# W2's low parts move from VectorE to POOL in the half slots of a mixture-of-experts layer

### Which function is being tuned?

```python
logits = relu(xf @ Wr1 + br1) @ Wr2 + br2
tg, ti = top_k(softmax(logits), 2)
tg = softmax(tg / 2)
out = silu(xf @ Ws1 + bs1) @ Ws2 + bs2          # shared expert, 256 -> 1024 -> 256
for e in range(8):
    h = silu(xf @ We1[e] + be1[e]) @ We2[e] + be2[e]
    w = sum(tg * (ti == e), axis=-1)
    out = out + w[:, None] * h
h = layernorm(h + out)
```

### Which lines change?

In a half slot POOL subtracts W2's high part from W2, right behind its h_hi and ahead of the send of the unit two before; VectorE no longer does, and its four sums follow each other. In full slots and shared units all stays. The low parts that POOL makes are counted on a semaphore of their own, and whoever waited for low parts (the loads of W2, the second product) waits for the one of the version in question.

```diff
+    def by_pool(v):
+        return 1 <= v <= SLOTS and half(FIRST + v - 1)
+
+    def w2l_count(v):
+        return sum(1 for i in range(v + 1) if by_pool(i) == by_pool(v))
...
+        s_w2l_pool = sem("s_w2l_pool")
+
+        def wait_w2l(engine, v):
+            engine.wait_ge(s_w2l_pool if by_pool(v) else s_w2l, w2l_count(v))
...
             def load_w2(v, e):
                 if v == 1:
-                    sp.wait_ge(s_w2l, 1)
+                    wait_w2l(sp, 0)
                 elif v == 2:
                     sp.wait_ge(s_inverse, 1)
                 else:
-                    sp.wait_ge(s_w2l, v - 1)
+                    wait_w2l(sp, v - 2)
...
+            def w2l(v):
+                pool.wait_ge(s_w2h, v + 1)
+                pool.tensor_tensor(w2_lo[v % 2], raw2[raw_of(v)], w2_hi[v % 2].bitcast(F32), ALU.subtract
+                                   ).then_inc(s_w2l_pool, 1)
...
                 hi(u)
+                if half(u):
+                    w2l(version(u))
                 if u - 2 >= FIRST:
                     send(u - 2)
...
             def g2(u, tiles=None, last=False):
                 wpar, par = version(u) % 2, u % 2
-                pe.wait_ge(s_w2l, version(u) + 1)
+                wait_w2l(pe, version(u))
...
             def slot(u):
                 give(u - 2)
                 if half(u):
-                    sums(u, (0, 1))
-                w2l(version(u))
-                if half(u):
-                    sums(u, (2, 3))
+                    sums(u, (0, 1, 2, 3))
+                else:
+                    w2l(version(u))
                 h1l(u, 0)
```

More of the change, by code:

```diff
@@ L966, in _ @@
             sp.wait_ge(s_w1l, SLOTS + 2)
-            sp.wait_ge(s_w2l, SLOTS + 2)
+            wait_w2l(sp, SLOTS)
+            wait_w2l(sp, SLOTS + 1)
             for u in (LAST - 2, LAST - 1):
```

### What does the profiler show before the change?

How to read it: one execution, slowest core, us unless ns; L and a number is a source line. 1 busy time by engine, 2 the same in 40 slices (tenths; PEclk the granted TensorE clock), 3 DMA queues, 4 the chain that set the end, 5 groups by cost and what they waited for, 6 DMA issues and landing times.

```text
span 463.2 us, 9043 instructions
## 1 busy us (share of the span) xinstructions
PE 432.9 (93%) x3414; PEld 392.3 (85%) x3414; DVE 355.0 (77%) x485; ACT 314.0 (68%) x577; POOL 236.3 (51%) x162
## 2 busy tenths in 40 slices
PE   2889999989999799999999999999999999999995
PEld 1766656446889699999999999999999999999995
DVE  4853976593489788789868788887888898785997
ACT  6862414473954569678868967787886778787465
POOL 3020699780000327486858948686784866261000
PEclk9999999999999899999999999999999999999998
DMA  8354341111000687478766847876684877213805
GB/s 287 107 162 149 103 187 47 39 51 47 0 1 3 239 289 275 154 279 282 264 233 226 290 176 283 278 258 241 226 296 169 289 272 262 104 46 101 276 2 181
DMA packets 28225, 83.08 MB, mean 179 GB/s; under 512 B 3525, under 2 KB 18446, under 8 KB 21398
## 3 DMA queue, kind: packets, MB, share of 16 engines
q1 hardware_dynamic: 24006, 71.49, 44.3%
q0 software_dynamic: 3744, 10.23, 5.8%
q10 hardware_dynamic: 432, 0.79, 0.5%
HBM read 72.78 MB, written 9.31 MB: 177 GB/s over the span
## 4 chain that ended last, share of the span: by engine, by line
PE 49%; DVE 14%; issue 5%; DMA 3%; POOL 1%; ACT 1%; SPq 0%; DVEq 0%; POOLq 0%; ACTq 0%
PE psum L1182 22%; PE psum L1167 18%; PE psum L1160 4%; PE psum L1162 2%; DVE hrow L1470 2%; DVE h_lo L1283 2%; PE psum L1196 2%; DMA xs<-rows_d,sources 2%; DVE stats L1454 1%; DMA raw<-ys_d 1%; DVE odd L1402 1%; DMA ys_d<-y,places 1%; POOL h_hi L999 1%; DVE w L1254 0%; ACT h_hi L1070 0%
## 5 line engine op out<-in xcount | busy, mean ns | idle before, releaser
L1283 DVE TENSOR_TENSOR h_lo<-scratch,h_hi 128x1024 fp32r<-128x1024 f32 (+1 forms) x64 | 68.1, 1069 | 26.0 <-POOL h_hi L999 19.9
L1005 POOL DMA_INDIRECT xs<-rows_d,sources x39 | 61.1, 1566 | 51.6 <-DVE sources L1434 33.5
L1182 PE MATMUL psum<-w,h_hi 128*128 128x256 f32 x464 | 83.4, 283 | 3.3 <-DVE h_lo L1283 3.3
L1012 POOL DMA_INDIRECT ys_d<-y,places x39 | 71.0, 1821 | 15.5 <-issue 8.2
L1182 PEld LDWEIGHTS psum<-w,h_hi 128*128 128x128 f32 x464 | 71.4, 191 | 3.7 <-issue 3.7
L1167 PE MATMUL psum<-x_split,w 128*128 128x256 f32 x576 | 71.4, 283 | 2.9 <-issue 1.6
L1167 PEld LDWEIGHTS psum<-x_split,w 128*128 128x128 f32 x576 | 69.2, 188 | 4.2 <-issue 2.4
L1182 PE MATMUL psum<-w,h_lo 128*128 128x256 f32 x232 | 64.9, 280 | 0.0
L1182 PE MATMUL psum<-w_hi,h_hi 128*128 128x256 f32 x208 | 59.7, 287 | 0.0
L1182 PE MATMUL psum<-w_hi,h_lo 128*128 128x256 f32 x208 | 58.8, 283 | 0.0
L1182 PE MATMUL psum<-w_lo,h_hi 128*128 128x256 f32 x208 | 58.8, 283 | 0.0
(11 more groups left out here) (216 smaller groups left out, 938.0 us busy)
## 6 DMA issues: line engine op xcount, KB each, us to landing
raw<-in_W_dram SPq DMA_DIRECT2D x28, 1024.0 KB, 5.2
odd<-in_W_dram SPq DMA_DIRECT2D x24, 1024.0 KB, 5.3
image<-in_x_dram SPq DMA_DIRECT2D x6, 768.0 KB, 7.3
rows_d<-hrow SPq DMA_DIRECT2D x4, 512.0 KB, 2.9
raw<-ys_d SPq DMA_DIRECT2D x8, 256.0 KB, 5.0
odd<-ys_d SPq DMA_DIRECT2D x8, 256.0 KB, 6.6
image<-in_x_dram SPq DMA_DIRECT2D x4, 384.0 KB, 6.5
b_rows<-in_b_dram SPq DMA_DIRECT2D x1, 1152.0 KB
```

The costliest lines, as they stand in the source:

```text
L1005: pool.indirect_dma_start(xs[:, u % 2, j, :], None, rows_d, bass.IndirectOffsetOnAxis(ap=sources[:, tile:tile + 1].bitcast(U32), axis=0)). ...
L1012: pool.indirect_dma_start(ys_d, bass.IndirectOffsetOnAxis(ap=places[:, tile:tile + 1].bitcast(U32), axis=0), y[:, u % 2, j, :], None).then ...
L1182: mm = pe.matmul(RB[:, 0:M] if last and j else G2[par][:, j * M:(j + 1) * M], h[:, par, ic, j * P:(j + 1) * P], w[wpar][:, ic, :], start=( ...
L1283: dve.tensor_tensor(h1_lo[:, at[0], at[1], at[2]], h1[:, at[1], at[2]], h1_hi[:, at[0], at[1], at[2]].bitcast(F32), ALU.subtract).then_inc ...
```

### How long did it take before?

| what | before |
|---|---|
| median of three runs | 463.43 us |
| the profiled execution's own time | 465.02 us |
| its span | 463.2 us |
| PE busy | 432.9 us, 93% |
| DVE (VectorE) busy | 355.0 us, 77% |
| ACT (ScalarE) busy | 314.0 us, 68% |
| POOL busy | 236.3 us, 51% |
| granted TensorE clock, mean | 0.99 |

### Did it help?

Run time went up by 6.5%.

The changed kernel takes 493.8 us (491.99 to 495.56, six runs) against 463.37 us (462.64 to 464.83, six runs): a ratio of 1.065 (1.0627 to 1.0673), 30 us slower. The profiled execution spans 491.8 us, 28.6 us more than before.

A forecast was written before the change was run, and what follows sets the result against it. The prediction took TensorE to bound the kernel in the slots. To 463.4 us it added 14 us of POOL's lateness less 2 us of stalls removed, 12 us net, giving 475 us, range 464 to 487.

The forecast's parts named there:

- the sum: Per half slot: 4.7 to 6.8 us added on POOL, about 1 and up to 2 us saved, leaving 2 to 4 us late.
- What POOL's subtraction costs: POOL's 128x2048 subtraction of W2 in a half slot, estimated at 4.7 to 6.8 us.
- The 3.38 us: POOL's time for a binary operation of half the size (128x1024) beside a busy VectorE, against 2.37 us otherwise.
- When W2's low parts are ready: In the half slot at 270: near 279 to 281 us, in time for the second product, starting after 285.
- contention seen in one direction only: POOL beside VectorE's subtractions: about 1 us saved on the h_hi cast, up to 2 us on the send.
- POOL's lateness in its queue: POOL late for the next full slot's h_hi cast: 1.7 us average over eight half slots, 14 us.
- there is no slack: From POOL's next cast through VectorE's low parts to TensorE's next first product: what POOL is late, TensorE waits.
- What a lighter VectorE gives back: First matmuls of a unit wait less for VectorE's low parts: 3 to 4 us at most, 2 us counted.

### Why was the prediction wrong?

The prediction was 475 us (464 to 487) and slower; it is slower, but 493.8 us, 30 us where 12 had been forecast. The main cause is one that the sum did not hold: while POOL subtracts two SBUF operands, VectorE's subtraction of two SBUF operands stands still. In each of the nine half slots (units of 128 tokens) POOL's 4.6 us ran over VectorE's subtraction for the low part of h (h_lo), which took 4.8 to 5.2 us instead of 0.68; W1's low parts, next in VectorE's list, were late for the next first product, and TensorE waited 2.5 to 2.9 us, 23.5 us in all. With POOL filling memory for 4.70 us at the same place, which reads nothing, h_lo took 0.68 us and the kernel 469.2 us. That is 24.6 of the 30 us, the slower clock behind the waits included.

The Trainium skill, page "SBUF — State Buffer", section "Who interferes with whom", has the rule: a VectorE instruction with two SBUF inputs contends with a GpSimd instruction that reads SBUF, not with one that only writes, and issue order decides who blocks. This case's traces agree on each part: POOL's subtraction began 0.15 us ahead and h_lo took 5.01 us; beside the fill it took 0.68 us; and where VectorE's subtraction began first, in the kernel before, POOL's cast took 1.76 us instead of 0.61.

Point by point:

- **What POOL's subtraction costs.** Forecast at 4.7 to 6.8 us, measured at 4.60 to 4.68 us: at the low end, right to 0.1 us. The 3.38 us behind the upper end is no duration of its own but the mean of 2.41 and 4.36 us. The Trainium skill, page "GPSIMD Engine Reference", section "3.1 Elementwise — side-by-side cycle accounting", gives 4.5 us against VectorE's 2.3 us for an addition of this size, and the traces agree (4.6 and 2.29 us).
- **When W2's low parts are ready.** Forecast at 279 to 281 us for a slot whose first VectorE instruction was at 270.95; after the change that instruction is at 279.83 and the low parts end at 287.80, 8.0 us behind it, which would be 278.9: right to 0.1 us. They are not what TensorE waits for.
- **The step that failed: contention seen in one direction only.** The prediction read that POOL's cast (1.76 us instead of 0.6) and its sends were stretched by VectorE's subtractions, and counted that as a saving. It is the same conflict that makes VectorE wait once POOL comes first. In the slots of the kernel before POOL has only casts and transfers, and most of them are short; the change put a long POOL instruction with two SBUF inputs beside h_lo, one place ahead of what TensorE needs next.
- **POOL's lateness in its queue.** Forecast as the whole price, 14 us. With the fill, which takes POOL as long but holds nobody, the kernel took 469.2 us against 463.5 us with neither fill nor subtraction: 5.7 us. That TensorE waits for POOL's lateness was right, the size was more than double. The forecast had 1.7 us at each of eight half slots; with the fill TensorE's waits grew at three places only, by 4.4 us in all. So "there is no slack" held behind three half slots and not behind the others. In the changed kernel itself all nine waits of TensorE stand behind the held h_lo instead. Where the next full slot's h_lo waited 2.89 us for POOL's second cast, POOL had itself stood idle for 0.77 us, waiting for ScalarE.
- **What a lighter VectorE gives back.** Forecast at 2 us. With the nine subtractions taken off VectorE and put nowhere the kernel took 463.5 us, 1.0001 of the time before: nothing. VectorE's 77% of busy time was no limit.
- **The clock, not in the sum at all.** Behind eight of the nine waits the granted clock fell to half (0.50 from 293 to 295 us in one), and a first product of 48 matmuls took 7.45 us instead of 5.95. Behind the ninth, of 2.47 us, it stayed full and the product took 5.93 us. TensorE's busy time is 443.0 us, against 431.6 in the run with neither fill nor subtraction: 11.4 us. With TensorE's waits, 23.5 against 4.8 us, that makes 30.1 us, where the spans (491.8 and 462.0 us) differ by 29.8. So over a third of the loss is TensorE running slower after it had waited.

The trace of the kernel before had already shown both directions at one place ahead of the slots, which the 3.38 us come from:

```profile
98.13 2.28 DVE L786 TENSOR_TENSOR w<-raw,w 128x2048 fp32r<-128x2048 f32 x1
98.27 4.36 POOL L310 TENSOR_TENSOR image<-image 128x1024 f32<-128x1024 f32 x1
100.34 3.45 DVE L789 TENSOR_TENSOR x_split<-xT,x_split 128x512 fp32r<-128x512 f32 x2
```

POOL began 0.14 us behind VectorE's subtraction of W1 and took 4.36 us, where the same form took 2.35 to 2.41 us at its other three places. Of VectorE's two subtractions of 128x512 that follow, the first took 2.84 us, ending 0.55 us after POOL, and the second 0.68.

What no run settles: with POOL's subtraction moved behind the send of results the kernel took 498.5 us, no less, and how that splits into holding VectorE and POOL's own lateness was not measured. Nor does any run show why the clock fell behind eight waits and not behind the ninth.

### What carries over to other kernels?

When work is moved to POOL, look at what runs beside it on VectorE and not only at whether POOL has time: in this kernel a POOL operation that reads SBUF and a VectorE operation with two SBUF operands ran one after the other. So 4.6 us on POOL can be 4.6 us off VectorE, to save 2.29 us there. If the trace before shows POOL's short instructions stretched beside VectorE's long ones, expect the reverse from a long one on POOL, and ask what stands next in VectorE's list. Cutting the operation up shortens each wait but makes POOL pay for the turns (8.0 us instead of 4.6), and where TensorE bounds the kernel, a wait can cost more than its length: here 18.7 us more of waits brought 11.4 us more of busy time at the lower clock. With the fill 4.4 us more of waits brought only 1.2 us, so this is no fixed rate.

### What did the runs show of the hardware that was not expected?

- An instruction that is held off is shown as busy, not as idle: h_lo's 5.01 us held 0.68 us of work. The page of the profile has VectorE 20.8 us busier with nine subtractions less, and the idle column before h_lo of the half slots shows 0.1 us.
- The two engines take turns by instruction. Four quarters of POOL's subtraction took 7.99 us, while VectorE's subtraction of W1, 2.29 us alone, took 3.38. VectorE's subtraction with one operand in PSUM took 0.68 us beside a quarter, as it does alone.
- The same length of wait did not always cost the clock. Behind three waits of 2.47 us a product of 48 matmuls took 7.45 us twice and 5.93 us once.
- POOL's indirect transfers are caught by it too. In the kernel before, the send that ran beside VectorE's 2.29 us subtraction took 2.92 us, the one just ahead of it 1.00:

```profile
275.68 1.00 POOL L1012 DMA_INDIRECT ys_d<-y,places  x1 [0.16 <-issue]
276.99 2.92 POOL L1012 DMA_INDIRECT ys_d<-y,places  x1 [0.30 <-issue]
...
276.75 2.29 DVE L1254 TENSOR_TENSOR w<-odd,w 128x2048 fp32r<-128x2048 f32 x1
```
